# One-core embedding tower: evenly paced row gathers, and first-quarter ids broadcast to all partitions by DMA and compared as integers

## The chip, the cores and the metric

The kernel runs on one core of a Trainium2 chip. The metric is the device time of one execution in microseconds (us). A core has the matrix engine PE (its weight loads, PEld, overlap its matmuls), the vector engine DVE, the scalar engine ACT, the general engine POOL and the sync engine SP, each with its own instruction queue, and 16 DMA engines that all of them share.

## The reference

32 tables of 1,000 to 125,000 rows of 64 numbers (float32) are looked up with 512 × 32 ids. For each of the 496 pairs of fields the reference computes a bilinear product of the two embeddings, appends 16 dense columns, and runs three layers.

```python
e = jnp.stack([tbl_0[ids[:, 0]], ..., tbl_31[ids[:, 31]]], axis=1)      # 512 x 32 x 64
left = jnp.einsum('bpd,pde->bpe', e[:, idx_i, :], W)                    # 496 pairs, W is 64 x 64
z = jnp.sum(left * e[:, idx_j, :], axis=-1)
h = jnp.concatenate([z, dense_ctx], axis=1)
h = jnp.maximum(h @ W_top1 + b_top1, 0.0)
h = jnp.maximum(h @ W_top2 + b_top2, 0.0)
y = h @ W_top3
```

## The kernel before

The batch is worked in four quarters ("parts") of 128 rows. Two fields make a tile of 128 columns, so there are 16 tiles (NP). A row gather is one indirect DMA, issued by POOL (L404): it fetches one field's 128 rows of 64 numbers for a part, with the ids in SBUF as indices. A turn (`turn`, L624) transposes tiles on PE so that the 64 columns lie on the partitions; DVE copies the result from PSUM to `xt` (`take_turned`, L477).

The eight fields of the last four tiles (12 to 15) have small tables. For part 0 alone they are not gathered: their tables are loaded whole, DVE compares row numbers with ids into a matrix of ones and zeros (L469, eight compares), and PE multiplies the tables by it (`look_up`, L613; steps h12 to h15). For that the ids of the 128 rows must lie along the free axis of all partitions. The kernel before casts the 128 × 8 ids to float (L463) and spreads them with eight matmuls against an identity (`spread_ids`, L606).

The pair products are done in 32 groups of four units per part ("mains", 128 in all, counted here from 0 in the order in which they stand). A main written with the letter C ("column" group, L647) takes 16 matmul records on PE, DVE multiplies (L514, L518), and PE reduces (L661, steps r). One with the letter A, D or P ("row" group, L637) takes four matmul records; DVE multiplies (L496), and the sum over 64 numbers is made by ACT (L443, 16 instructions with an accumulator each), DVE (L553, steps s) or POOL (L417, five halvings, and L427). Each record of a matmul stands with a weight load on PEld.

The order of all of this is written out by hand in `ORDER`, one string per part: "27A" is group 27 as a row group for ACT, "t0-3" the turn of tiles 0 to 3, h a lookup, r reductions, f and z the folding of sums, a, b, c the three layers, "+" a step of the next part. PE and DVE run through it in this order. PE's results go through three PSUM slots (`left`); the semaphore `left_taken` counts DVE's takes.

POOL's queue holds first all gathers: 24 for part 0 (tiles 0 to 11) at once, then 32 for each further part, in pairs (one tile), pair j behind the take of main 3j/2 of the part before (`paced`, L342), and for parts 2 and 3 behind all mains of the part two earlier, whose buffer they take. Behind all gathers come the halvings for P groups. SP's queue holds the ids of the small tables (`hot_ids`, 4 KB), all ids (64 KB), the eight tables (256 KB each), the 32 weight tiles `w` (256 KB each; from the eleventh on each waits for gathers of part 0), the dense columns, and, behind the last lookup, the weights of the layers.

## Time and profile before

| | |
|---|---|
| three runs | median 306.12 us (304.10 to 309.34) |
| profiled execution | 304.67 us, of which the span from the first to the last instruction is 302.8 us |
| mean granted clock of PE | 0.881 |
| busy: PE, PEld | 238.7 us (79%), 151.3 us (50%) |
| busy: DVE, ACT, POOL | 193.5 us (64%), 183.6 us (61%), 146.8 us (48%) |

Busy times are those of the profiled execution. Matmuls are pipelined and the ends of their records are modelled, so a busy PE is not PE at its best. The span differs from one stage to the next: up to 45 us the gathers of part 0, the tables and the weights come in; then the mains run, with gathers beside them until 235 us; then mains without gathers, and the layers.

### The profile page before, as it was taken

What the parts mean: (1) busy time and instruction counts of PE and PEld (TensorE: products, weight loads), DVE (VectorE), ACT (ScalarE), POOL (GpSimd) and SP (SyncE); (2) the same over time, 40 slices, a digit from 0 to 9 for tenths busy, and PEclk for the clock granted to TensorE, in tenths of its full rate; (3) what the DMA queues carried; (4) which work ended last, traced back from release to release, by engine and by line L of the source; (5) the groups of instructions that cost most, each with busy time, mean ns of one, the idle gap of its engine ahead of it and who ended that gap; (6) DMA issues with size and microseconds to landing.
All of it is one profiled execution on the core that took longest, in us unless ns stands there. A gap on an engine that the chain in (4) does not pass through costs nothing.

```text
span 302.8 us, 6571 instructions
## 1 busy us (share of the span) xinstructions
PE 238.7 (79%) x2016; PEld 151.3 (50%) x2016; DVE 193.5 (64%) x245; ACT 183.6 (61%) x1669; POOL 146.8 (48%) x187
## 2 busy tenths in 40 slices
PE   4721198896865999388858997597988899999996
PEld 4610185653433666164445673154544565455685
DVE  5900016563672796465932995576476899999993
ACT  0000007446774997483566967467885789999980
POOL 5777306446637004454646207472664521588820
PEclk9955569599779599779977999579999999999999
DMA  6999726001001000010001001010100000000000
GB/s 204 372 363 278 227 70 219 18 17 29 18 16 26 5 2 16 17 22 21 17 17 29 11 1 25 13 26 10 28 21 17 9 3 2 2 1 2 2 2 0
DMA packets 11064, 16.52 MB, mean 55 GB/s; under 512 B 3715, under 2 KB 3718, under 8 KB 10902
## 3 DMA queue, kind: packets, MB, share of 16 engines
q1 hardware_dynamic: 7190, 12.17, 12.0%
q0 software_dynamic: 3840, 3.94, 5.9%
q8 instruction: 16, 0.26, 0.3%
q14 instruction: 18, 0.15, 0.2%
HBM read 16.10 MB, written 0.00 MB: 53 GB/s over the span
## 4 chain that ended last, share of the span: by engine, by line
PE 54%; issue 17%; DVE 15%; another core or an unknown queue 13%; DVEq 0%
PE left L637 18%; PE left L647 15%; PE zsum L661 6%; DVE prod_col L518 5%; PE left L620 5%; DVE prod_act L496 4%; PE left L713 3%; PE left L723 2%; PE left L628 2%; DVE prod_col L514 1%; DVE sums L553 1%; DVE prod_col L469 1%; PE left L732 1%; PE zsum L610 1%
## 5 line engine op out<-in xcount | busy, mean ns | idle before, releaser
L443 ACT ACTIVATE prod_act<-prod_act 128x64 f32<-128x64 f32 x832 | 174.8, 424 | 50.5 <-issue 26.3
L404 POOL DMA_INDIRECT rows<-tbl_dram,ids x120 | 113.6, 947 | 120.7 <-DVE prod_act L496 42.0
L443 ACT ACTIVATION_READ_ACCUMULATOR prod_act<-prod_act 128x1 f32 x832 | 161.8, 336 | 13.6 <-issue 13.4
L518 DVE TENSOR_TENSOR prod_col<-left,xt 128x256 f32<-128x256 f32 (+3 forms) x72 | 61.3, 862 | 58.3 <-remote 47.7
L637 PE MATMUL left<-w,xt 64*128 64x512 f32 x288 | 84.2, 679 | 17.0 <-DVE prod_col L518 8.9
L647 PEld LDWEIGHTS left<-xt,w 64*128 64x128 f32 x896 | 65.6, 209 | 33.1 <-issue 21.1
L647 PE MATMUL left<-xt,w 64*128 64x128 f32 x896 | 71.7, 300 | 10.4 <-issue 9.1
L496 DVE TENSOR_TENSOR prod_act<-left,rows 128x1024 f32<-128x1024 f32 x52 | 62.4, 1217 | 8.7 <-PE left L637 3.6
L637 PEld LDWEIGHTS left<-w,xt 64*128 64x128 f32 x288 | 27.1, 202 | 44.6 <-issue 15.1
L661 PE MATMUL zsum<-prod_col,selector 128*32 128x256 f32 x448 | 37.7, 396 | 5.3 <-issue 5.0
L417 POOL TENSOR_TENSOR prod_pool<-prod_pool 128x512 f32<-128x512 f32 (+4 forms) x50 | 30.3, 607 | 20.8 <-DVE prod_pool L496 17.6
L443 ACT ACT_TABLE_LOAD x1 | 1.3, 1283 | 46.4 <-DVE prod_act L496 46.4
L661 PEld LDWEIGHTS zsum<-prod_col,selector 128*32 128x32 f32 x448 | 13.1, 110 | 29.0 <-issue 22.1
L620 PE MATMUL left<-prod_col,z 128*64 128x128 f32 x64 | 9.5, 386 | 16.8 <-issue 15.9
L475 DVE COPY xt<-left 128x128 f32<-128x128 f32 x4 | 1.2, 292 | 28.1 <-remote 22.6
L620 PEld LDWEIGHTS left<-prod_col,z 128*64 128x64 f32 x64 | 6.9, 202 | 18.1 <-issue 18.1
L628 PE MATMUL left<-ident,rows 128*128 128x128 f32 x60 | 9.5, 291 | 5.0 <-DVE prod_col L518 3.9
L514 DVE TENSOR_TENSOR prod_col<-left,xt 128x256 f32<-128x256 f32 x32 | 13.3, 415 | 0.0
L496 DVE TENSOR_TENSOR prod_dve<-left,rows 128x1024 f32<-128x1024 f32 x10 | 12.2, 1217 | 0.4 <-PE left L637 0.4
L496 DVE TENSOR_TENSOR prod_pool<-left,rows 128x1024 f32<-128x1024 f32 x10 | 12.2, 1216 | 0.0
L553 DVE TENSOR_REDUCE sums<-prod_dve 128x16 f32<-128x1024 f32 x10 | 11.9, 1209 | 0.0
L713 PE MATMUL left<-z,w 128*128 128x256 f32 (+1 forms) x64 | 11.8, 335 | 0.0
(42 smaller groups left out, 105.6 us busy)
## 6 DMA issues: line engine op xcount, KB each, us to landing
w<-pair_w_dram SPq DMA_DIRECT2D x32, 256.0 KB, 2.8
rows<-tbl_dram,ids POOLq DMA_INDIRECT x120
z<-tbl_dram SPq DMA_DIRECT2D x4, 256.0 KB
w<-tbl_dram SPq DMA_DIRECT2D x4, 256.0 KB
w<-w_top_dram SPq DMA_DIRECT2D x1, 1024.0 KB
w<-w_top_dram SPq DMA_DIRECT2D x1, 512.0 KB
dense<-dense_t_dram SPq DMA_DIRECT2D x16, 2.0 KB
ids<-ids_dram SPq DMA_DIRECT2D x1, 64.0 KB, 2.1
```

What stands on the lines that cost most here:

```text
L404: pool.indirect_dma_start(out=rows[:, part % ROW_BUFS, n, h, :], out_offset=None, in_=a[f"tbl_{f}"], in_offset=bass.IndirectOffsetOnAxis(a ...
L417: pool.tensor_tensor(prod[:, :, :width], prod[:, :, :width], prod[:, :, width:2 * width], ALU.add).then_inc(pool_halved, 1)
L443: op = act.activation(p, p, ACT.Copy, accum_out=acc[:, k:k + 1])
L496: dve.tensor_tensor(out.rearrange("p (h j) d -> p h (j d)", h=2), slot(item).rearrange("p (h j) -> p h j", h=2), other.unsqueeze(1).to_bro ...
L514: op = dve.tensor_tensor(out[:, :, i, :], inp[:, :, i, :], xt[:, part % 2, n - 1:n + 1, :], ALU.mult)
L518: op = dve.tensor_tensor(out[:, :, i:i + count, :], inp[:, :, i:i + count, :], other, ALU.mult)
L620: mm = pe.matmul(slot(item)[D * h:D * h + D, :PB], hot_tables[i + h][:, k, :], hot[:, i + h, k, :], start=(k == 0), stop=(k == HOT_PER - 1 ...
L628: mm = pe.transpose(slot(item)[:, PB * i:PB * i + PB], rows[:, part % ROW_BUFS, n + i, :, :].rearrange("p h d -> p (h d)"), ident[:])
L637: mm = pe.matmul(slot(item)[:, BANK * half:BANK * half + BANK], xt[own, part % 2, n, :], w[own, g, :, :], start=True, stop=True)
L647: mm = pe.matmul(slot(item)[:, col:col + PB], w[own, g, i, :], xt[own, part % 2, moving_of(unit, half), :], start=True, stop=True)
L661: mm = pe.matmul(zsums(pair)[32 * s:32 * s + 32, :], selector[:, 30 - 2 * q:62 - 2 * q], prod_col[:, c % COL_BUFS, half, odd::2, :], start ...
L713: mm = pe.matmul(slot(item)[:, :n], w1[:, c, P * k:P * k + P], z[:, c, SPANS[i]], start=(c == 0), stop=(c == NZ - 1))
```

## The change

Five things are changed. (1) After the first 24 gathers (12 tiles), gather k stands behind the take of main int(0.9 k), one by one and not in pairs, and not before the mains of the part two earlier are done (`fetches`). (2) POOL's halvings stand at their mains, among the gathers. (3) The ids of the eight small fields come by a broadcast DMA onto all partitions (128 × 1024 integers, 512 KB, into the last buffer of `prod_act`) and are compared there as integers with the row numbers; casts and `spread_ids` are gone. (4) A turn is done in two halves of 64 rows, each with a transpose of 64 columns into its own PSUM bank; the copy puts the halves together. (5) `ORDER` and the order of the gathered tiles are new: 61 column, 52 ACT, 6 DVE and 9 POOL groups, where there were 56, 52, 10 and 10, and h15 stands behind three mains.

```diff
 ORDER = [
-    "h12 h13 h14 h15 27A t0-3 31C 24C 2A 30C r2 1C 0C r1 t8-11 3A 29C 17C 22A r2 12A 14C 16C 19C 20A r1 t4-7 r1 25A "
-    "23C 5A 9A r2 28D 6C 18A 7C r2 21C 13A 26A 11C 15A r2 s0.28 r1 8C 4C +t7-12 r1 10C",
-    "r1 t13-15 26A 19C 22A 29C r2 30C 15A f0 t4-6 18A 25A z0 17C 31C 8C r4 11C 28C 10D 2A r2 t0-3 27A 20A 9A 6C r2 "
-    "3A 23C 14C 7C 21C r2 4C 5A s1.10 1C 12A r4 16C 24C +t8-15 0C 13A",
-    "r1 30C 29C 23C r2 26A 17C 15A 28D r1 f1 22A z1 13A 10D 25A s2.10 r1 s2.28 r1 a0.3 a0.2 12A 3A 2A 31C a0.0 t0-7 "
-    "24D 19C 4C 27A r2 8C 21P 16C 0C r2 18A 5A 6C 1C a0.1 +t8-15 7D s2.24 20A 9A s2.7 b0 11P +12A +19C +23D r2 +2A "
-    "+20A +17C r1 +16D +31C +3A +22A r2 14P",
-    "15A t0-7 c0 29P 9A 30C 24P 1C r1 f2 z2 11P 5A 13A r2 25A 7P 8C 6C 4P r3 18A 21P 26A 0C 14P r2 s3.23 a1.2 a1.0 "
-    "a1.1 s3.16 r1 28D 27A 10D",
-    "a1.3 e3 y3 s3.28 s3.10 b1 d2 f3 z3 c1 a2.0 a2.1 a2.2 a2.3 b2 c2",
+    "h12 h13 h14 t0-2 30C 27A 0C h15 t7 24A 2A 31C 3A 11A r3 t3-6 28A 10C 5C 7C 25A r2 8C 1C 29A 6C r3 t8-11 9A 4C "
+    "21A 12C r1 19C 23A 16C r2 26C 13A 15C 17C r3 +t7-12 22C 18A 20C 14C",
+    "19C r2 21A 18A 25A r2 t4-6 26C 15C 8C 13A r1 f0 t13-15 17C z0 6C 23A 22C r4 11A 31C 29A r1 28A 9A 24A 27A r3 "
+    "t0-3 3A 16C 10C 12C 20C r1 7C 0C 30C r4 +t11-15 2A 5C 1C 4C +29A r3 +t8-10 +23A 14C",
+    "30C 17C 31C r3 22C 26C 18A 28A 15D f1 z1 21A 25A 13A r3 11A 19C 12D a0.1 s2.15 a0.3 t4-7 t0-3 2A 5C 9A 27A "
+    "s2.12 r1 a0.2 14D 8C 6C 20C r2 16C 10C 1C 7P 3A r3 +t11-15 24A 4P 0C",
+    "a0.0 t6-10 29A 31C 23A 30C r2 26D 21A s2.14 s3.26 18A b0 11A 25A 9A 3A r3 t0-5 7P 19C 12P 0C f2 z2 c0 15P 8C "
+    "14C 27A r3 24A 10P 1C 6C 4P r3 28A 20P 2A a1.0 16D 22P 17C 13A 5D",
+    "r3 s3.16 a1.2 a1.3 a1.1 e3 s3.5 y3 b1 f3 z3 d2 a2.0 a2.1 a2.2 a2.3 c1 b2 c2",
 ]
...
 GATHERS = [
-    [0, 1, 2, 3, 8, 9, 10, 11, 4, 5, 6, 7],
-    [7, 8, 9, 10, 11, 12, 13, 14, 15, 4, 5, 6, 0, 1, 2, 3],
-    [8, 9, 10, 11, 12, 13, 14, 15, 4, 5, 6, 7, 0, 1, 2, 3],
-    [8, 9, 10, 11, 12, 13, 14, 15, 0, 1, 2, 3, 4, 5, 6, 7],
+    [0, 1, 2, 3, 7, 4, 5, 6, 8, 9, 10, 11],
+    [7, 8, 9, 10, 11, 12, 4, 5, 6, 13, 14, 15, 0, 1, 2, 3],
+    [11, 12, 13, 14, 15, 8, 9, 10, 4, 5, 6, 7, 0, 1, 2, 3],
+    [11, 12, 13, 14, 15, 6, 7, 8, 9, 10, 4, 5, 0, 1, 2, 3],
 ]
 
 
+
+
+ROW_BUFS = 2
+AT_ONCE = 12
+PACE = 0.9
+
+
+def fetches():
+
+    out = {}
+    todo = [(part, n, h) for part in range(PARTS) for n in GATHERS[part] for h in range(2)][2 * AT_ONCE:]
+    last = 0
+    for k, (part, n, h) in enumerate(todo):
+        free = max(MAINS.index((part - ROW_BUFS, g)) for g in range(NG)) if part >= ROW_BUFS else 0
+        last = max(last, free, int(PACE * k))
+        out.setdefault(MAINS[last], []).append((part, n, h))
+    return out
...
+        hot_ids = prod_act[:, ACT_BUFS - 1, :, :].rearrange("p e d -> p (e d)").bitcast(I32)
...
-            sp.dma_start(hot_ids[:], a["hot_ids"]).then_inc(hot_ids_loaded, 16)
+            sp.dma_start(hot_ids, a["hot_ids"].to_broadcast([P, len(HOT_FIELDS) * PB])).then_inc(hot_ids_loaded, 16)
...
-            for part in range(PARTS):
-                if part >= ROW_BUFS:
-                    pool.wait_ge(left_taken, max(SLOT["main", part - ROW_BUFS, g] for g in range(NG)) + 1)
-                for j, n in enumerate(GATHERS[part]):
-                    if part:
-                        pool.wait_ge(left_taken, SLOT[("main",) + paced(part, j)] + 1)
-                    for h in range(2):
-                        f = FIELDS[2 * n + h]
-                        pool.indirect_dma_start(
-                            out=rows[:, part % ROW_BUFS, n, h, :], out_offset=None,
-                            in_=a[f"tbl_{f}"],
-                            in_offset=bass.IndirectOffsetOnAxis(ap=ids[:, part, f:f + 1].bitcast(U32), axis=0),
-                        ).then_inc(rows_loaded[part % ROW_BUFS][n], 16)
...
-            if HALVED:
-                pool.wait_ge(sums_zero, 1)
-            halved = 0
-            for i, (part, g) in enumerate(HALVED):
-                pool.wait_ge(left_taken, SLOT["main", part, g] + 1)
...
+
+            def fetch(part, n, h):
+                f = FIELDS[2 * n + h]
+                pool.indirect_dma_start(
+                    out=rows[:, part % ROW_BUFS, n, h, :], out_offset=None,
+                    in_=a[f"tbl_{f}"],
+                    in_offset=bass.IndirectOffsetOnAxis(ap=ids[:, part, f:f + 1].bitcast(U32), axis=0),
+                ).then_inc(rows_loaded[part % ROW_BUFS][n], 16)
...
+            for n in GATHERS[0][:AT_ONCE]:
+                for h in range(2):
+                    fetch(0, n, h)
+            pool.wait_ge(sums_zero, 1)
+            after = fetches()
+            for part, g in MAINS:
+                if WAY[part, g] == "P" or (part, g) in after:
+                    pool.wait_ge(left_taken, SLOT["main", part, g] + 1)
                 if WAY[part, g] == "P":
-                    if part >= 2:
-                        pool.wait_ge(folded, part - 1)
-                    last = prod.rearrange("p (h u o) d -> p h u o d", h=2, o=2)
-                    pool.tensor_tensor(sums_of(part, g), last[:, :, :, :, 0], last[:, :, :, :, 1], ALU.add
-                                       ).then_inc(pool_summed, 1)
+                    add_halves(part, g)
+                for at in after.get((part, g), []):
+                    fetch(*at)
...
-            dve.tensor_copy(row_cast[:], row_no[:]).then_inc(hot_casts, 1)
             dve.wait_ge(hot_ids_loaded, 16)
-            dve.tensor_copy(hot_cast[:], hot_ids[:]).then_inc(hot_casts, 1)
             for i in range(len(HOT_FIELDS)):
-                if i == 0:
-                    dve.wait_ge(hot_casts, 2)
-                if i % 4 == 0:
-                    dve.wait_ge(ids_spread, min(i + 4, len(HOT_FIELDS)))
-                dve.tensor_tensor(hot[:, i, :, :], spread(i).unsqueeze(1).to_broadcast([HOT_P, HOT_PER, PB]),
-                                  row_cast[:].unsqueeze(2).to_broadcast([HOT_P, HOT_PER, PB]), ALU.is_equal
+                own = hot_ids[:HOT_P, PB * i:PB * i + PB]
+                dve.tensor_tensor(hot[:, i, :, :], own.unsqueeze(1).to_broadcast([HOT_P, HOT_PER, PB]),
+                                  row_no[:].unsqueeze(2).to_broadcast([HOT_P, HOT_PER, PB]), ALU.is_equal
                                   ).then_inc(hot_made, 1)
...
-                dve.tensor_copy(xt[:, part % 2, n:n + count, :].rearrange("p n b -> p (n b)"), slot(item)[:, :PB * count]
-                                ).then_inc(left_taken, 1)
+                halves = slot(item).rearrange("p (h c) -> p h c", h=2)[:, :, :D * count]
+                dve.tensor_copy(xt[:, part % 2, n:n + count, :].rearrange("p n (h b) -> p h n b", h=2),
+                                halves.rearrange("p h (n b) -> p h n b", b=D)).then_inc(left_taken, 1)
 
...
-            def spread_ids():
-                pe.wait_ge(ident_ready, 1)
-                pe.wait_ge(hot_casts, 2)
-                for i in range(len(HOT_FIELDS)):
-                    pe.matmul(spread(i), hot_cast[:, i:i + 1].to_broadcast([P, HOT_P]), ident[:], start=True, stop=True
-                              ).then_inc(ids_spread, 1)
...
-                    mm = pe.transpose(slot(item)[:, PB * i:PB * i + PB],
-                                      rows[:, part % ROW_BUFS, n + i, :, :].rearrange("p h d -> p (h d)"), ident[:])
+                    for half in range(2):
+                        own = slice(D * half, D * half + D)
+                        mm = pe.transpose(slot(item)[:, BANK * half + D * i:BANK * half + D * i + D],
+                                          rows[own, part % ROW_BUFS, n + i, :, :].rearrange("p h d -> p (h d)"),
+                                          ident[own, own])
                 mm.then_inc(left_done, 1)
...
-            spread_ids()
+            pe.wait_ge(ident_ready, 1)
...
-    arrays["hot_ids"] = arrays["ids"][:PB, HOT_FIELDS]
+    arrays["hot_ids"] = arrays["ids"][:PB, HOT_FIELDS].T.reshape(1, -1)
```

## Rows read from the trace of the kernel before

**Rows 1.** The page: span, and the chain that ended last by engine

```profile
span 302.8 us, 6571 instructions
...
PE 54%; issue 17%; DVE 15%; another core or an unknown queue 13%; DVEq 0%
```

**Rows 2.** Waits: engine, line, releaser; us in total, times, longest us

```profile
DVE prod_col L518 <- remote: 47.7, 11, 7.0
```

**Rows 3.** Windows: us; busy (records) of PE, PEld, DVE, ACT, POOL; clock, DMA, GB/s

```profile
45.00:237.00 192.00, 155.35 (x1362) 95.84 (x1363) 120.81 (x145) 129.44 (x1150) 91.84 (x97) 0.88 0.11 26
...
237.00:291.00 54.00, 52.95 (x432) 29.97 (x430) 53.46 (x66) 51.01 (x492) 31.26 (x60) 1.00 0.01 2
```

**Rows 4.** Windows of gather bursts and of stretches without them

```profile
145.10:156.30 11.20, 7.61 (x62) 4.21 (x61) 5.81 (x7) 6.17 (x51) 7.25 (x8) 0.97 0.11 23
...
156.30:158.10 1.80, 1.58 (x11) 1.28 (x12) 1.80 (x4) 1.80 (x20) 0.32 (x1) 0.50 0.00 0
...
158.10:166.50 8.40, 7.04 (x62) 5.13 (x60) 2.98 (x4) 5.87 (x53) 5.35 (x6) 0.74 0.13 26
...
171.00:182.60 11.60, 11.60 (x168) 8.46 (x168) 11.60 (x17) 9.09 (x87) 0.30 (x1) 1.00 0.01 2
...
221.40:230.00 8.60, 6.53 (x64) 3.38 (x60) 4.23 (x6) 6.02 (x54) 5.33 (x6) 1.00 0.12 26
```

**Rows 5.** Timeline of PE: start us, us, instruction [idle before <-releaser]

```profile
37.53 6.40 PE L620 MATMUL left<-prod_col,w 128*64 128x128 f32 x63 [1.03 <-issue]
...
153.25 0.39 PE L647 MATMUL left<-xt,w 64*128 64x128 f32 x2 [1.03 <-issue]
...
154.69 0.39 PE L647 MATMUL left<-xt,w 64*128 64x128 f32 x2 [1.04 <-issue]
...
156.11 1.23 PE L647 MATMUL left<-xt,w 64*128 64x128 f32 x7 [1.04 <-issue]
...
229.63 0.70 PE L661 MATMUL zsum<-prod_col,selector 128*32 128x256 f32 x7 [0.34 <-issue]
```

**Rows 6.** Timeline of POOL: first and last gathers of bursts

```profile
32.54 0.95 POOL L404 DMA_INDIRECT rows<-tbl_dram,ids  x1 [0.30 <-issue]
...
116.16 0.94 POOL L404 DMA_INDIRECT rows<-tbl_dram,ids  x1 [18.38 <-DVE prod_act L496]
...
153.54 0.94 POOL L404 DMA_INDIRECT rows<-tbl_dram,ids  x1 [0.30 <-issue]
...
182.30 0.95 POOL L404 DMA_INDIRECT rows<-tbl_dram,ids  x1 [12.19 <-DVE prod_col L518]
...
221.05 0.95 POOL L404 DMA_INDIRECT rows<-tbl_dram,ids  x1 [2.37 <-DVE prod_col L514]
...
227.32 0.95 POOL L404 DMA_INDIRECT rows<-tbl_dram,ids  x1 [0.31 <-issue]
```

**Rows 7.** Timeline of DVE: first compares, first main, mains 87 and 88, the last

```profile
5.81 4.62 DVE L469 TENSOR_TENSOR prod_col<-zsum,row_cast 128x1024 f32<-128x1024 f32 x4 [2.31 <-PE zsum L610]
...
45.03 1.23 DVE L496 TENSOR_TENSOR prod_act<-left,rows 128x1024 f32<-128x1024 f32 x1 [0.78 <-PE left L637]
...
232.14 2.35 DVE L496 TENSOR_TENSOR prod_act<-left,rows 128x1024 f32<-128x1024 f32 x2
...
290.34 1.22 DVE L496 TENSOR_TENSOR prod_dve<-left,rows 128x1024 f32<-128x1024 f32 x1
```

**Rows 8.** DMA issues: queue, count, KB each, median us to landing

```profile
w<-pair_w_dram SPq DMA_DIRECT2D x32, 256.0 KB, 2.8
...
ids<-ids_dram SPq DMA_DIRECT2D x1, 64.0 KB, 2.1
...
hot_ids<-hot_ids_dram SPq DMA_DIRECT2D x1, 4.0 KB, 1.6
```

**Rows 9.** Lines by form: busy us, mean ns of one; idle before

```profile
L628 PE MATMUL left<-ident,rows 128*128 128x128 f32 x60 | 9.5, 291 | 5.0 <-DVE prod_col L518 3.9 <-issue 1.0
...
L553 DVE TENSOR_REDUCE sums<-prod_dve 128x16 f32<-128x1024 f32 x10 | 11.9, 1209 | 0.0
```

More of the change, by code:

```diff
@@ L168 @@
 GOES = {way: [at for at in MAINS if WAY[at] == way] for way in "CADP"}
-HALVED = [at for at in MAINS if WAY[at] in "PQ"]
 DVE_SUMS = [step[1:] for step in STEPS if step[0] == "sum"]
@@ L324, in slot @@
             return left[:, SLOT_OF[item], :]
-        def spread(i):
-            return (zsum, acc)[i // 4][:HOT_P, PB * (i % 4):PB * (i % 4) + PB]
         def zsums(pair):
@@ L340, in sums_of @@
             return a.rearrange("p (u h r) -> p h u r", u=GU, h=2)[:, :, :, 2 * q:2 * q + 2]
-        def paced(part, j):
-            ahead = [at for at in MAINS if at[0] == part - 1]
-            return ahead[3 * j // 2]
         def gathers(part, n):
@@ L373, in _ @@
                 if k >= 10:
-                    sp.wait_ge(rows_loaded[0][GATHERS[0][min((k - 10) // 2 + 1, HOT_FROM - 1)]], 32)
+                    sp.wait_ge(rows_loaded[0][GATHERS[0][min((k - 10) // 2 + 1, AT_ONCE - 1)]], 32)
                 sp.dma_start(w[:, g, :, :], a["pair_w"][g]).then_inc(w_loaded[g], 16)
@@ L419, in _ @@
                     halved += 1
-                    if width > D // 4 or WAY[part, g] == "P":
-                        pool.wait_ge(pool_halved, halved)
+                    pool.wait_ge(pool_halved, halved)
                     width //= 2
-                if WAY[part, g] == "P":
-                    if part >= 2:
-                        pool.wait_ge(folded, part - 1)
-                    last = prod.rearrange("p (h u o) d -> p h u o d", h=2, o=2)
-                    pool.tensor_tensor(sums_of(part, g), last[:, :, :, :, 0], last[:, :, :, :, 1], ALU.add
-                                       ).then_inc(pool_summed, 1)
+                if part >= 2:
+                    pool.wait_ge(folded, part - 1)
+                last = prod.rearrange("p (h u o) d -> p h u o d", h=2, o=2)
+                pool.tensor_tensor(sums_of(part, g), last[:, :, :, :, 0], last[:, :, :, :, 1], ALU.add
+                                   ).then_inc(pool_summed, 1)
+            for n in GATHERS[0][:AT_ONCE]:
[6 more added lines that the diff above has]
+                    pool.wait_ge(left_taken, SLOT["main", part, g] + 1)
+                if WAY[part, g] == "P":
+                    add_halves(part, g)
+                for at in after.get((part, g), []):
+                    fetch(*at)
         @block.scalar
@@ L545, in sum_rows @@
                     dve.wait_ge(folded, part - 1)
-                if WAY[part, g] == "D":
-                    dve.wait_ge(left_taken, SLOT["main", part, g] + 1)
-                    prod = prod_dve[:, GOES["D"].index((part, g)) % DVE_BUFS, :, :]
-                else:
-                    i = HALVED.index((part, g))
-                    dve.wait_ge(pool_halved, sum(2 if WAY[at] == "Q" else 5 for at in HALVED[:i + 1]))
-                    prod = prod_pool[:, i % POOL_BUFS, :, :D // 4]
+                dve.wait_ge(left_taken, SLOT["main", part, g] + 1)
+                prod = prod_dve[:, GOES["D"].index((part, g)) % DVE_BUFS, :, :]
                 dve.tensor_reduce(sums_of(part, g), prod.rearrange("p (h u o) d -> p h u o d", h=2, o=2), AXIS.X, ALU.add
```

13 lines of the change are left out of this document (5 added, 8 removed).

## Prediction

> **What bounds the kernel now.** Read first the span and the chain that ended last [rows 1]: PE holds half of it, but 17% is "issue" (an engine waited for nothing shown) and 13% "another core or an unknown queue", though there is one core. The list of waits [rows 2] says who pays: DVE lost 47.7 us in 11 waits, up to 7.0 us each, for a releaser that the trace cannot name. The table by stage [rows 3] says where: from 45 to 237 us DVE is busy 120.8 of 192 us; from 237 to 291 us, with hardly a gather left, 53.5 of 54.
>
> The bursts [rows 4] show the cause. A stretch with eight gathers holds 62 matmul records in 11.2 us, others with six 62 in 8.4 and 64 in 8.6 us: the same number, however long. A stretch without gathers holds 168 in 11.6 us. So some 62 matmuls and as many weight loads are in stock when a burst begins; when they are used up PE gets two records per 1.43 us (at 153.25, 154.69, 156.11), until shortly after the last gather [rows 5]. I read this as PE's instructions coming in over the DMA engines, behind the gathers' packets. The time from the last gather's end on POOL to PE's return grows with the burst [rows 5, 6]: 229.63 − 228.27 = 1.36 us after six, 156.11 − 154.48 = 1.63 after eight, 37.53 − 33.49 = 4.04 after the first 24. That is some 0.15 us a gather over POOL's pitch of 1.25 us (221.05 to 227.32 in five steps). A gather thus blocks instructions for about 1.40 us.
>
> The gather phase, from the first main group at 45.03 to the end of main 86 (counting from 0) at 232.2 [rows 7], is 187.2 us, and adds up so: 96 gathers × 1.40 = 134.4; two pauses of POOL, 18.38 and 12.19 us long [rows 6] (the old pacing puts a quarter's 32 gathers behind 23 mains), 30.6; the rest, 22.2, is the refilling of the stock. Behind it, 41 mains take 232.2 to 291.56 [rows 7], 59.4 us, or 1.45 a main; the end takes 302.8 − 291.6 = 11.2.
>
> **The change, part by part.**
>
> *Even gathers.* After the first 24, gather k follows main int(0.9 k), so 1.11 a main in place of 1.33. Parts 1 to 3 fetch behind mains 0 to 27, 31 to 56, and 65 to 85, with a bunch of four at 31 and of ten at 65; mains 28 to 30 and 57 to 64, eleven, have none. The number does not fall: 134.4 us stay. The eleven cost 11 × 1.45 = 15.9. Unknown is the refilling. Below: 0, if the room between two gathers is used as it comes. Above: as now, 22.2 us for 69 mains with gathers, 0.32 each, × 75 = 24. I take 16: nearer to the row there is, but less, because the long stalls that are in the 22.2 also let the granted clock fall (0.50 behind the burst of eight, against 1.00 in the pause [rows 4]), and single gathers should leave shorter ones. Phase: 134.4 + 15.9 + 16 = 166.3 (150.3 to 174.3), against 187.2 now. DVE, with 120.8 us of work in the stage as it is now, and ACT, with 129.4 [rows 3], both fit into that; ACT is what comes next if more were gained.
>
> Each single gather now waits for the take of its own main, and everything later on POOL waits behind it: the gathers after it, and the adds. That costs nothing while the rows come well before their turns: part 1's turn of tiles 7 to 12 stands behind main 27, its gathers behind mains 0 to 9; part 3's first turn stands behind main 92, its gathers behind 65. The nearest is some ten mains, or 15 us. The cover goes only if POOL falls back by that much, which the ten at main 65 (14 us) don't do against 27 mains.
>
> *The mains behind it* are 42 instead of 41, × 1.45 = 60.9. The new mix (61 column, 52 ACT, 6 DVE, 9 POOL groups for 56, 52, 10, 10) drops four reductions of 1.21 us on DVE [rows 9] and adds five column groups' reductions on PE; I take the two as equal (at ±5). POOL's adds now stand among its gathers, but the first of them (main 91) comes after the last gather (85), so none waits for the other.
>
> *The first eight ids.* Removed: two casts, 16 matmul records and 16 loads of spreading. Added: a 512 KB broadcast in place of 4 KB, at the head of SP's queue, so the ids, the tables and the weights stand behind it, and POOL's first gather waits for the ids. Landing took 1.6 us for 4 KB, 2.1 for 64 KB and 2.8 for 256 KB [rows 8]: per 512 KB 2 × 1.2 = 2.4 us more, or by the 64 KB row 0.5 × 512 / 60 = 4.3; nothing, if the transfers overlap fully. I take 1.9 for the gathers, near the 256 KB row; the whole blocked time of 24 gathers, which ends at 37.53 now [rows 5], ends at 39.4. The compares can start at about 5, not 5.81 [rows 7]: no loss, but no gain, since PE has no instructions anyway. Of the stock at the start, 16 records went to spreading; now they go to lookups. And h15's 32 records move behind three mains. From 37.53 PE made up 63 lookups in 6.4 us [rows 5], to 43.9; now some 15 are left ahead of the first turn: 4.9 us less, then about 1 us for the turn and its copy. First main on PE: 39.4 + 1.5 + 1 = 41.9, 2 us earlier; h15 returns as 3.3 us of PE work behind 0C, mostly under DVE's first three mains. Stage: −1 (−3 to +1.5). The last weights (w_top), which SP holds until h15 is taken, start some 5 us later; they are wanted only behind main 78.
>
> The compares now read both inputs from SBUF, where one came from PSUM. Four take 4.62 us [rows 7], so the eight 9.2, beside POOL's first gathers. If each made POOL wait, the stage would lose up to 9.2 us; I take 0, since the trace shows nothing of the kind, and keep 9.2 as a rival.
> The Trainium skill speaks against this edit (SBUF — State Buffer, Who interferes with whom): a vector operation with two SBUF inputs shares a locked port with a GpSimd instruction that reads SBUF. No operation in this trace pairs the two; by that rule the sum would be the rival's, by the rows it is the forecast's.
>
> *Turns by halves.* 60 transposes of 128 columns [rows 9] become 120 of 64, on two row halves as the mains use. If they cost nothing, 9.5 us of PE are freed, half of it beside DVE's work; against it, 60 more matmuls and 60 more loads have to be fetched, one stock's worth. I take 0 (−4 to +3). The copies move as many elements.
>
> *Sum.* Start 45.0 − 1 = 44.0; phase 166.3; later mains 60.9; end 11.2: span 282.4. This execution took 304.67 for a span of 302.8, so 1.9 more: 284.3. The median of the runs, 306.12, lies 0.5% above that execution: **285 us**.
>
> **Rivals.**
>
> *Nothing is gained (same).* DVE takes two ACT groups in 2.35 us [rows 7]; at that pace 0.9 main is 1.06 us, less than POOL's 1.25, and gathers follow each other as in a burst. PE starves, mains stop, and the refilling is as now or more, plus stalls behind the bunch of ten (14 us). With refilling at 24 instead of 16, and half of the ten gathers' 14 us lost besides: 285 + 8 + 7 = 300, to 308 if all of it and the start's +1.5 are. For it: all 96 gathers still have to pass. Against: fewer gathers a main. The same time comes out if the stalls are not instruction fetch at all.
> The Trainium skill (Runtime: NRT & Kernel Launch, Instruction fetch mechanics) calls the cost of fetching the next block mostly hidden. The trace disagrees as far as my reading of its 47.7 us holds; by that sentence this rival would be the likeliest.
>
> *Slower.* Fetching may need a quiet time after each gather before it starts again. Bursts pay it once for six or eight gathers, single ones each time. PE's return 1.36 us after a burst of six [rows 5, 6], less 6 × 0.15, leaves 0.46 us that would be such a time. 83 single gathers × 0.46 = 38, less the 16 taken: 285 + 22 = 307; at 0.6, 319. It decides when the time a gather blocks, with all that follows, passes some 1.85 us against 1.40 + 0.17 taken. For it: the stock is full only after pauses of two us. Against: in the 1.8 us from 156.3 PE ran 11 records and had 62 more in stock for the burst behind [rows 4], so fetching is fast once it runs.
>
> *Compares lock out gathers:* each of the eight holds one gather back by up to its 1.15 us, so the 24 gathers, and with them PE's return, end up to 9.2 us later. At 8 of these, 293. Against: PE would still have its stock, and the weights, which wait for the rows, are no later than PE.
>
> *Full relief:* refilling at 0, 269; less if the bunches too are covered by the stock. ACT's 129 us and DVE's 121 in a phase of 150 leave room for it.
>
> **How the numbers follow.** Forecast (270 to 292) 0.55; compares 0.08; nothing gained (295 to 308) 0.17; slower (307 to 330) 0.12; full relief (below 270) 0.08. The likeliest's own range is 270 to 292; 268 to 308 leaves out some 0.05 below and 0.12 above. Faster than 300 (2%, about what a measurement of this kernel can tell from no change): 0.55 + 0.08 + 0.08 + 0.03 = 0.74; slower than 312: 0.1; between: 0.16.
>
> **What would show it.** The list of waits: DVE's unnamed waits of 47.7 us fall to 25 to 30, in more and shorter pieces. The phase from the first main to the last gather is 160 to 175 us. Mean granted clock rises from 0.881. POOL's gathers stand 1.5 to 2 us apart, with one burst of ten at about two thirds of the phase, behind which PE starves for 5 us or more. First matmul of a main at 41 to 43 us; first gather at 5 to 6. I am wrong if PE dribbles at one record per 0.7 us between single gathers, if the first gathers stretch beyond 1.25 us beside the compares, or if the phase stays at 187.

## The result, and the profile after

| | median, us | range | against the kernel before, beside it |
|---|---|---|---|
| kernel before | 307.61 | 304.10 to 309.34 | |
| changed kernel | 301.07 | 298.81 to 304.37 | ratio 0.9791 (95%: 0.9745 to 0.9837) |

The change gains 2.1% (1.6 to 2.6% by the interval), 6.5 us, where 21 were forecast. The profiled execution took 299.51 us, its span is 297.7, against 282.4 forecast.

The page of the changed kernel, span and chain (answers to [rows 1]), then PE's turns (to [rows 9]) and the landing of the broadcast of the ids (to [rows 8]):

```profile
span 297.7 us, 6854 instructions
...
PE 68%; issue 15%; DVE 6%; another core or an unknown queue 4%; DMA 4%; POOL 2%; SPq 0%; DVEq 0%
...
L620 PE MATMUL left<-ident,rows 64*128 64x64 f32 x120 | 7.6, 240 | 4.7 <-DMA rows<-tbl_dram,ids 3.8
...
prod_act<-hot_ids_dram SPq DMA_DIRECT2D x1, 512.0 KB, 4.1
```

Its waits (to [rows 2]; us in total, times, longest us):

```profile
DVE prod_col L520 <- remote: 44.3, 8, 15.3
DVE xt L481 <- remote: 18.3, 4, 7.1
DVE prod_act L498 <- remote: 11.4, 3, 8.5
```

The row that the prediction rested on fell from 47.7 to 44.3 only, and its longest wait grew from 7.0 to 15.3. What DVE waited for without a name ("remote") is 74 us in the three rows, as in the kernel before, where xt (22.6) and h (3.9) join the 47.7. Part of that belongs to the start, with its first 24 gathers: behind it, DVE's nameless waits are 55 us in the kernel before (from 45 us on) and 50 in the changed one (from 50 us on).

Its timeline of POOL (to [rows 6]), the first gathers, the pause and the burst at two thirds, and the last gather:

```profile
5.39 1.73 POOL L400 DMA_INDIRECT rows<-tbl_dram,ids  x1 [3.83 <-DMA ids<-ids_dram]
...
11.81 1.96 POOL L400 DMA_INDIRECT rows<-tbl_dram,ids  x1 [0.30 <-issue]
14.07 0.94 POOL L400 DMA_INDIRECT rows<-tbl_dram,ids  x1 [0.30 <-issue]
...
159.56 0.94 POOL L400 DMA_INDIRECT rows<-tbl_dram,ids  x1 [0.30 <-issue]
172.53 0.94 POOL L400 DMA_INDIRECT rows<-tbl_dram,ids  x1 [12.03 <-DVE prod_col L520]
...
187.50 0.94 POOL L400 DMA_INDIRECT rows<-tbl_dram,ids  x1 [0.30 <-issue]
...
227.05 0.94 POOL L400 DMA_INDIRECT rows<-tbl_dram,ids  x1 [2.20 <-DVE prod_col L516]
```

For 12 us POOL waits for a row buffer to come free; then 13 gathers go out in a row, from 172.53 to 187.50. What that does to PE (to [rows 5]) and DVE (to [rows 7]):

```profile
46.63 1.98 PE L610 MATMUL left<-prod_col,w 128*64 128x128 f32 x15 [1.72 <-issue]
...
186.86 0.37 PE L640 MATMUL left<-xt,w 64*128 64x128 f32 x1 [0.84 <-issue]
...
191.08 0.82 PE L640 MATMUL left<-xt,w 64*128 64x128 f32 x5 [1.03 <-issue]
```

```profile
4.92 9.17 DVE L470 TENSOR_TENSOR prod_col<-prod_act,row_no 128x1024 f32<-128x1024 int32 x8 [1.51 <-DMA prod_act<-hot_ids_dram]
...
50.25 2.36 DVE L498 TENSOR_TENSOR prod_act<-left,rows 128x1024 f32<-128x1024 f32 x2 [1.01 <-PE left L630]
...
191.29 2.35 DVE L520 TENSOR_TENSOR prod_col<-left,xt 128x1024 f32<-128x1024 f32 x2 [15.32 <-remote]
```

PE gets one to three records at a time and is back only at 191.08, and DVE stands still for 15.32 us. The gathers are anything but single: taking starts more than 2 us apart as the border, five of the 96 paced ones stand alone, and the others come in bursts of 3 to 8, with this one of 13.

The windows up to the last gather's end and behind it tell most about all that follows (columns as in [rows 3]). Before:

```profile
0.00:235.92 235.92, 175.38 (x1502) 112.13 (x1503) 133.27 (x164) 129.09 (x1149) 114.43 (x127) 0.85 0.23 69
235.92:302.80 66.88, 63.28 (x515) 39.21 (x513) 60.18 (x81) 54.56 (x523) 32.32 (x61) 1.00 0.01 2
```

After:

```profile
0.00:227.99 227.99, 163.98 (x1542) 107.60 (x1544) 127.74 (x159) 127.67 (x1150) 117.62 (x127) 0.85 0.25 74
227.99:297.70 69.71, 67.12 (x624) 43.60 (x620) 61.62 (x86) 54.38 (x522) 29.04 (x54) 1.00 0.01 2
```

The gathers end 7.9 us earlier, with 5.5 us less of DVE's work done by then; what is left takes 2.8 us more.

### The profile page after: what moved, and what is told of

Read it like the earlier page. It is cut to its first block, busy times and chain, and to the rows that moved or that the text cites. A ratio compares the mean times of both kernels' runs of the same rounds, so it can differ in the third digit from the quotient of the medians.

```text
span 297.7 us, 6854 instructions
## 1 busy us (share of the span) xinstructions
PE 231.1 (78%) x2160; PEld 151.2 (51%) x2160; DVE 189.4 (64%) x243; ACT 182.0 (61%) x1669; POOL 146.7 (49%) x181
## 3 DMA queue, kind: packets, MB, share of 16 engines
q0 software_dynamic: 3840, 3.94, 6.3%
## 4 chain that ended last, share of the span: by engine, by line
PE 68%; issue 15%; DVE 6%; another core or an unknown queue 4%; DMA 4%; POOL 2%; SPq 0%; DVEq 0%
PE left L640 25%; PE left L630 22%; PE zsum L654 9%; PE left L706 4%; PE left L716 2%; DMA rows<-tbl_dram,ids 2%; DVE prod_act L498 2%; POOL rows L400 2%; PE left L610 2%; DVE prod_col L520 2%; PE left L620 2%; DMA ids<-ids_dram 1%; PE zsum L680 1%; PE left L725 1%
## 5 line engine op out<-in xcount | busy, mean ns | idle before, releaser
L449 ACT ACTIVATION_READ_ACCUMULATOR prod_act<-prod_act 128x1 f32 x832 | 162.6, 322 | 11.7 <-issue 11.3
L640 PE MATMUL left<-xt,w 64*128 64x128 f32 x976 | 85.8, 302 | 28.6 <-issue 24.0
L640 PEld LDWEIGHTS left<-xt,w 64*128 64x128 f32 x976 | 74.8, 208 | 53.2 <-issue 38.3
L520 DVE TENSOR_TENSOR prod_col<-left,xt 128x1024 f32<-128x1024 f32 (+3 forms) x77 | 66.6, 884 | 53.5 <-remote 44.3
L630 PE MATMUL left<-w,xt 64*128 64x512 f32 x268 | 75.7, 669 | 2.1 <-DVE prod_col L516 2.0
L654 PE MATMUL zsum<-prod_col,selector 128*32 128x256 f32 x488 | 33.9, 384 | 3.1 <-issue 3.1
L654 PEld LDWEIGHTS zsum<-prod_col,selector 128*32 128x32 f32 x488 | 14.2, 109 | 22.9 <-issue 10.3
L481 DVE COPY xt<-left 128x512 f32<-128x512 f32 (+4 forms) x15 | 10.2, 686 | 21.0 <-remote 18.3
L610 PE MATMUL left<-prod_col,w 128*64 128x128 f32 x64 | 7.3, 344 | 18.1 <-issue 18.1
L610 PEld LDWEIGHTS left<-prod_col,w 128*64 128x64 f32 x64 | 5.6, 175 | 19.5 <-issue 19.5
L706 PEld LDWEIGHTS left<-z,w 128*128 128x128 f32 x64 | 10.3, 203 | 4.0 <-DVE prod_act L498 2.6
L620 PE MATMUL left<-ident,rows 64*128 64x64 f32 x120 | 7.6, 240 | 4.7 <-DMA rows<-tbl_dram,ids 3.8
```

The source lines that it names most:

```text
L449: op = act.activation(p, p, ACT.Copy, accum_out=acc[:, k:k + 1])
L520: op = dve.tensor_tensor(out[:, :, i:i + count, :], inp[:, :, i:i + count, :], other, ALU.mult)
L610: mm = pe.matmul(slot(item)[D * h:D * h + D, :PB], hot_tables[i + h][:, k, :], hot[:, i + h, k, :], start=(k == 0), stop=(k == HOT_PER - 1 ...
L620: mm = pe.transpose(slot(item)[:, BANK * half + D * i:BANK * half + D * i + D], rows[own, part % ROW_BUFS, n + i, :, :].rearrange("p h d - ...
L630: mm = pe.matmul(slot(item)[:, BANK * half:BANK * half + BANK], xt[own, part % 2, n, :], w[own, g, :, :], start=True, stop=True)
L640: mm = pe.matmul(slot(item)[:, col:col + PB], w[own, g, i, :], xt[own, part % 2, moving_of(unit, half), :], start=True, stop=True)
```

## The experiments

The kernel before ran beside each group of runs: its median was 308.5 to 308.9 us beside most, 301.4 beside early10, part09, swap10, rows64, pload and swap11. Across that border ratios are compared as well as times. "Product" in the expectations means a main. nogather, half, spload, rows64 and pload are one execution each.

**1. Is it the gathers at all?** nogather fetches all 16 pairs once, at the start, and half drops every second paced gather:

```
nogather: - after = fetches()        + after = {}     (every part uses rows[:, 0])
          - for n in GATHERS[0][:AT_ONCE]:   + for n in GATHERS[0][:AT_ONCE] + [12, 13, 14, 15]:
half:       for k, (part, n, h) in enumerate(todo):
          +     if h: continue
```

> The changed kernel, in which parts 1 to 3 use the rows gathered for part 0: all 16 pairs of tiles are gathered once at the start (32 gathers, not 24), and the 96 paced gathers are left out. Theory of the prediction (each gather holds back the fetch of PE's and ACT's instructions for about 1.4 us): without them the middle runs at the 1.35 us a product that the last 42 products take, so 124 products x 1.35 to 1.45 = 167 to 180 us, plus a start of about 50 and an end of 14, plus 2 around the span: 233 to 246 us, and VectorE's waits for PE fall from 44 us to under 12. Rival 1 (the waits are PE's own work, its clock or its matmuls, and have nothing to do with gathers): 295 to 305 us. Rival 2 (instructions are fetched too slowly anyhow, and gathers only add to it): 255 to 275 us.

Measured: 239.8 us, span 238.0. DVE's nameless waits did not fall under 12, but all 31 us lie before 53.5 us, in the start with its 32 gathers; behind that there is none. The gathers are the cause, and rivals 1 and 2 of this expectation fall.

> The changed kernel without every second paced gather (of each pair of tiles in parts 1 to 3 the second is left out; its rows are zeros or those of part 0), so 48 gathers stand at every second product or so. If a stock of fetched instructions covers a single gather (the prediction's theory): 1.4 us blocked of each 2.9 us leaves 1.5 us for the instructions of two products, so nearly all of the waits go: within 8 us of the kernel with no paced gather at all. If each gather costs the same wherever it stands (no stock): half way between that kernel and 301, about 268 to 272 us.

Measured: 243.49 us, 3.7 above nogather: a gather every 2.8 us on average is nearly free. The base is a little unfair, as nogather has eight gathers more at its start. Against a kernel with the same start and no paced gather that blocks (pload below, 229.53), 48 gathers cost 14 us, 0.3 each; with all 96, at the pace of 1.0 (pace10 below, 283.37), the other 48 cost 40 more, 0.8 each. Behind 50 us DVE has one nameless wait left, 6.9 us, and it ends at 142.62, behind the longest burst, seven gathers that wait for a row buffer until 132.28. That is what a stock of instructions would do; the stock itself no trace shows.

**2. The pace.** oldpace puts the old rule back, pace10 and pace11 change one constant:

```
oldpace: - last = max(last, free, int(PACE * k))
         + ahead = [at for at in MAINS if at[0] == part - 1]
         + last = max(last, free, MAINS.index(ahead[3 * GATHERS[part].index(n) // 2]))
pace10:  - PACE = 0.9   + PACE = 1.0        pace11: + PACE = 1.1
```

> The changed kernel with one line put back: gathers go by the old rule, in pairs after three products for two pairs, counted in the part before, in place of one after each 0.9 product. If the even spacing carries the gain (the prediction's theory, which gave it most of 20 us): 306 to 314 us. If the even spacing is given back (the bunches that remain at the row buffers' release and behind POOL's sums cost what the pairs cost): 299 to 304 us. If the spacing hurts: under 298 us.

Measured: 310.06 us, ratio 1.0121 (1.0038 to 1.0203). So the even spacing is worth 9.0 us by time (10 by ratio), and all else in the change loses 1.2% (0.4 to 2.0).

> The changed kernel with PACE 1.0 in place of 0.9: gather k is released by product k, so that no gather of part 2 or 3 stands ready before its row buffer is free (at 0.9 some ten are released together there). If what the prediction missed is the bunches that are left (the bunch of 13 about 172 to 188 us keeps VectorE idle for 15 us): 288 to 296 us. If a gather costs the same in a bunch and alone, so that only their number counts: 298 to 304 us.

Measured: 283.37 us, ratio 0.9206 (0.9154 to 0.9258). One constant, and 17.7 us more than the change itself brought, more also than either expectation had. At 1.0 hardly a gather stands ready before its row buffer is free, and the bursts are of 8 at most. The same windows for pace10:

```profile
0.00:229.92 229.92, 178.26 (x1726) 115.89 (x1728) 145.67 (x181) 140.85 (x1292) 124.50 (x139) 0.89 0.25 74
229.92:281.80 51.88, 49.32 (x438) 32.44 (x434) 44.01 (x63) 39.47 (x381) 22.62 (x42) 1.00 0.01 2
```

The last gather ends at 229.92, no earlier than at 0.9 (227.99). But by then DVE has done 145.7 us of work, not 127.7, and 17.8 us less is left. POOL's gaps of over 2 us between paced gathers, less the pitch of 1.25, sum to 66 us here and 67 in the changed kernel. I read it so: it is the same gathering time, but there two pauses (5.77 and 12.03 us) use up gaps while PE has all it needs, and then PE starves through a burst.

**3. The bunch.** In ten10 and early10 ten gathers go out at product 66, with a gap behind them or none; part09 has 0.9 within a part but nothing ahead of its buffer:

```
ten10:   + at = 66 if 66 <= k < 76 else int(PACE * k)                (PACE = 1.0)
early10: + last = max(last, free, k if k < 66 else max(66, k - 9))
part09:  + last = max(last, free, 32 * (k // 32) + int(PACE * (k % 32)))   (PACE = 0.9)
```

> The kernel with PACE 1.0 in which ten gathers (66 to 75) are all released by product 66, as the pace of 0.9 did by product 65, and nothing else. Theory (a bunch outlasts the stock of fetched instructions, and what PE loses in it isn't given back): ten gathers in a row take 12.5 us, the stock lasts about 6, and of the six left some is won back in the gap of nine products that follows: 287 to 292 us, with VectorE idle for 5 us or more in one piece about 165 to 180 us. Rival (only the number of gathers counts, the gap gives all back): 282 to 285 us.

Measured: 287.9 us, ratio 0.9355 (0.927 to 0.944): 4.5 us for the bunch, and the wait is there in one piece:

```profile
183.65 2.35 DVE L521 TENSOR_TENSOR prod_col<-left,xt 128x1024 f32<-128x1024 f32 x2 [13.82 <-remote]
```

So some 9 of the 13.8 us are made up elsewhere. The rival, that the gap gives all back, falls.

> PACE 1.0 with ten gathers released by product 66, as in ten10, but with no gap behind them: every later gather also stands nine products earlier (k - 9), as in the changed kernel, whose last is released by product 85 or so. If it is this that the changed kernel lost: the 4.5 us of the bunch, and nine products that no longer stand between gathers, where they cost about 0.45 us of fetching, but behind them at 1.35 us, 9 x 0.9 = 8 us: 292 to 298 us. If only the bunch costs: 286 to 289 us.

Measured: 288.74 us, ratio 0.9583 (0.9505 to 0.9661): 5.4 us above pace10 by time, where only the bunch was to cost, but 3.8% or 11.6 us by ratio, where the gap was to cost too. Its windows:

```profile
0.00:218.20 218.20, 161.67 (x1562) 104.75 (x1562) 128.82 (x159) 125.74 (x1153) 117.61 (x127) 0.88 0.26 77
218.20:287.50 69.30, 65.92 (x600) 42.53 (x600) 60.54 (x84) 54.17 (x520) 29.01 (x54) 1.00 0.01 2
```

The last gather ends 11.7 us earlier than in pace10, but 17.4 us more is left behind it: gathers that end early give back what they gain. How much more than in ten10 is lost without the gap stays open, between 1 and 7 us.

> PACE 0.9 counted anew from each part's first product (32 x part + 0.9 x k), so that the spacing within a part is that of the changed kernel, but nothing waits for a row buffer and comes in a bunch; after each part a gap of three products. If the bunches and the products behind the last gather made the loss: the last gather stands at 91, not 95, 4 x 0.9 = 3.6 us, 284 to 289 us. If the closer spacing itself outruns the fetch: 293 to 300 us.

Measured: 289.6 us (its four executions 287.0 to 291.7), ratio 0.9591 (0.9468 to 0.9714): nearer to the first expectation, 6.2 us above pace10 by time, 11.9 by ratio. So each of the two, the gathers standing ahead and the closer spacing, takes a part of the 17.7 us; how it divides stays open, since between calls the two ways of comparing differ.

**4. The start.** hold10 keeps the paced gathers back by three products, psum10 puts the compares' second operand into PSUM:

```
hold10:  - int(PACE * k)   + 3 + int(PACE * k)                      (PACE = 1.0)
psum10:  + row_ps = acc[:HOT_P, :HOT_PER].bitcast(I32)
         + dve.tensor_copy(row_ps, row_no[:])
         - row_no[:].unsqueeze(2)   + row_ps.unsqueeze(2)           (PACE = 1.0)
```

> The kernel with PACE 1.0, each paced gather three products later (3 + k in place of k). There, products 0 and 1 are taken while the first 24 gathers still run, and the two gathers that they release prolong the time in which PE's lookups come one by one, to 45.7 us. Theory: PE's lookups come back 2.5 us earlier (43.2), and the whole ends 1.5 to 3 us earlier: 280.5 to 282 us. Rival (what isn't gathered there is gathered later at the same cost): 283 to 284 us.

Measured: 280.94 us, ratio 0.9166 (0.9074 to 0.9257). The time is as expected (2.4 us less than pace10), but the ranges of the ratios overlap. In the trace the mechanism is there: PE's lookups run again from 42.79 us (43.2 expected, 45.65 in pace10).

> The kernel with PACE 1.0, in which the row numbers of the compares are first copied to PSUM, so that each compare reads one operand from SBUF, not two. In the changed kernel the first four gathers beside the compares take 1.73 to 1.97 us on GpSimd, and 0.95 later. Theory (two SBUF operands of VectorE keep GpSimd from the memory): all gathers take 0.95, the first 24 end 3.7 us earlier, and the whole 2 to 4 us earlier: 279 to 281.5 us. Rival 1 (the gathers are slow there for another reason, their cold code or the loads beside them): still 1.7 to 2.0 us each, 283 to 284 us. Rival 2 (gathers faster, but the lookups behind them don't come earlier): 282.5 to 284 us.

Measured: 283.2 us, ratio 0.9214 (0.9128 to 0.93). The first gathers of psum10:

```profile
5.35 1.10 POOL L401 DMA_INDIRECT rows<-tbl_dram,ids  x1 [3.79 <-DMA ids<-ids_dram]
6.76 0.94 POOL L401 DMA_INDIRECT rows<-tbl_dram,ids  x1 [0.30 <-issue]
```

The compares' two SBUF operands did hold POOL up: 1.73 to 1.97 us become 1.10 and 0.94. Yet the whole gains nothing (rival 2): the gathers now block PE earlier, from about 13 us on, and PE, back at 39.34 and not 45.65, still has to do 32 lookups late, ahead of its fourth product, which starts at 47.36 us (47.33 in pace10).

**5. The other parts alone**, on the kernel before: b_ids has the broadcast and the compares as integers, b_halves the half turns.

```
b_ids:    - sp.dma_start(hot_ids[:], a["hot_ids"])   (spread_ids and the casts left out)
          + sp.dma_start(hot_ids, a["hot_ids"].to_broadcast([P, len(HOT_FIELDS) * PB]))
b_halves: - mm = pe.transpose(slot(item)[:, PB * i:PB * i + PB], rows[:, ...], ident[:])
          + for half in range(2): mm = pe.transpose(..., rows[own, ...], ident[own, own])
```

> The kernel before with one part of the change alone: the eight ids of the first quarter by a broadcast DMA, compared as integers, and the spreading by PE left out (16 fewer matmuls). Prediction: the start 1 us earlier, 306 to 308 us. What the changed kernel's trace showed: the start gains nothing, for the first four gathers lose 3.7 us beside the compares: 307 to 311 us. Rival (the earlier compares let PE fetch and finish its 128 lookups before the gathers block it): 295 to 303 us.

Measured: 308.42 us, ratio 1.0043 (0.9974 to 1.0112). No gain; the rival of an earlier return of PE falls.

> The kernel before with one part of the change alone: a turn of a pair of tiles as two 64x64 transposes per tile, not one of 128x128, copied in the same number of copies. Prediction: the 60 turns are worth 1.9 us (9.5 against 7.6 us of PE): 305 to 308 us beside a kernel before at about 307.5. Rival (more instructions through a fetch that is already the bound, 60 more transposes and loads): 308 to 313 us.

Measured: 307.71 us, ratio 1.0007 (0.995 to 1.0065). Nothing either way. The loss of 1.2% in oldpace, which holds both, is then left to the new order with its mix, to POOL's sums standing among the gathers, or to how the parts meet; that was not tried.

**6. What in a gather blocks?** The prediction said its packets. spload has SyncE bring as many rows by plain transfers, pload has GpSimd do so in its own queue, and rows64 halves each paced gather (the rows they bring are not those asked for, or are left out):

```
spload: + sp.dma_start(rows[:, p % ROW_BUFS, n, h, :], a[f"tbl_{FIELDS[2 * n + h]}"][:P, :])
pload:  + pool.dma_start(rows[:, part % ROW_BUFS, n, h, :], a[f"tbl_{f}"][:P, :])
rows64: - out=rows[:, ...], ap=ids[:, part, f:f + 1]   + out=rows[own, ...], ap=ids[own, part, f:f + 1]
```

> The changed kernel, in which each paced gather of parts 1 to 3 is replaced, at the same product, by a plain DMA of SyncE of the first 128 rows of the same table (as many rows and bytes into the same place, other rows). If what blocks the instructions is a gather by GpSimd (its descriptors, its queue): 240 to 250 us, as without gathers. If any transfer of 128 rows of 256 B stands in their way: 290 to 303 us.

Measured: 229.24 us, even under the range, and below nogather, which has eight gathers more at the start.

> The changed kernel, in which the paced gathers bring 64 rows each (the first 64 of a part; the others are zeros or stale), not 128, at the same places. If a gather blocks the instructions by its rows (half as many, 0.7 us): about the kernel with half of the gathers, 242 to 255 us. If it blocks by being issued, whatever it brings: 290 to 303 us.

Measured: 298.04 us; a gather of 64 rows takes POOL 0.90 us and one of 128 rows 0.94, and blocks nearly as much.

> The changed kernel, in which each paced gather of parts 1 to 3 is replaced, at the same place of GpSimd's queue, by a plain DMA of GpSimd of the first 128 rows of the same table (the same bytes into the same place, other rows, no ids). If it is the issue by GpSimd that holds the instructions back, indirect or not: 290 to 303 us. If only the indirect form does: 228 to 246 us.

Measured: 229.53 us. The page of pload, then the same queue's row on the page of the changed kernel:

```profile
span 227.7 us, 6854 instructions
...
q0 software_dynamic: 3840, 3.94, 6.4%
...
ACT 75%; PE 9%; issue 7%; DMA 5%; POOL 2%; DVE 1%; SPq 0%; ACTq 0%
...
L401 POOL DMA_DIRECT2D rows<-tbl_dram x96 | 51.3, 539 | 65.8 <-DVE prod_col L524 37.4
```

```profile
q0 software_dynamic: 3840, 3.94, 6.3%
```

The same queue carries the same 3840 packets and 3.94 MB, and behind the start nothing is blocked: from 50 us on DVE has no nameless wait, PE runs through, and ACT becomes the bound. So it is neither the bytes nor the queue nor that GpSimd issues them, but the indirect gather. (The plain ones also read rows that lie in sequence; that the addresses matter wasn't separated, but rows64 speaks against it.)

**7. How far does it go?** hold105 is hold10 with PACE 1.05; swap10 (on hold10) and swap11 (on pace11) issue a product's gathers ahead of POOL's own sums:

```
swap10, swap11: - if WAY[part, g] == "P": add_halves(part, g)
                  for at in after.get((part, g), []): fetch(*at)
                + if WAY[part, g] == "P": add_halves(part, g)
```

> The changed kernel with PACE 1.1. A theory that comes from the runs so far: a gather blocks 1.4 us wherever it stands, and between gathers a product needs about 0.45 us of fetching, so that the stretch with gathers is 96 x 1.4 + 0.45 for each of its products, and each product that the pace puts inside it costs 0.45 us there and not the 1.35 us of the stretch after. From 1.0 to 1.1 some 9 to 10 products move in: 9 us less, 273 to 276 us. Rival 1 (1.0 was better only for the bunch of ten, and there is none left to take away): 282 to 285 us. Rival 2 (the last gathers now come late: they stand only two products ahead of the turns that need them): 284 to 292 us, with PE's turns waiting for gathers in part 3.

Measured: 280.42 us, ratio 0.9192 (0.9068 to 0.9317): the theory's 273 to 276 failed, and neither rival's range holds the time. Near the end of pace11 stands what rival 2 named:

```profile
227.65 0.88 DVE L534 TENSOR_SCALAR h<-left,b 128x256 f32<-128x256 f32 x2 [3.20 <-remote]
...
233.72 2.36 DVE L498 TENSOR_TENSOR prod_act<-left,rows 128x1024 f32<-128x1024 f32 x2 [2.94 <-DMA rows<-tbl_dram,ids]
```

> PACE 1.05 and the paced gathers three products later: the holding back that took 2.5 us off PACE 1.0, and half of the way to 1.1. If the two gains add: 5 products x 0.9 = 4.5 us off 280.9, 275 to 278 us. If the holding back and the slower pace give the same thing twice (both only move gathers later): 279 to 281 us.

Measured: 285.54 us, ratio 0.9317 (0.9213 to 0.942), slower than both expectations: the last nine gathers go out in a row behind one of POOL's sums, from 222.06 to 232.07 us, and DVE waits 5.37 us in one piece at 235 us.

> PACE 1.0, three products later (hold10, 280.9 us), and GpSimd issues the gathers of a product before it sums a product of its own, not after. In hold10 and the slower paces the last gathers pile up behind GpSimd's sums. If the piles cost: 277 to 280 us. If the gathers only change places with the sums: 280 to 282 us.

Measured: 278.67 us, ratio 0.9243 (0.9158 to 0.9328): less by time, not by ratio, so not told apart from hold10.

> PACE 1.1 (280.4 us) with GpSimd's gathers of a product ahead of its sums. In PACE 1.1 VectorE waited 2.9 us for a gather's rows and 3.2 and 2.0 us for PE near the end, where gathers pile up behind the sums. If these piles kept it from its forecast: 274 to 278 us. If the last gathers are late by the pace itself: 279 to 283 us.

Measured: 275.91 us, ratio 0.9181 (0.9109 to 0.9252), within the expectation by time. Its windows:

```profile
0.00:229.04 229.04, 178.12 (x1760) 114.70 (x1760) 153.40 (x189) 148.71 (x1371) 124.15 (x139) 0.91 0.26 74
229.04:274.20 45.16, 41.79 (x402) 27.89 (x400) 35.76 (x54) 31.42 (x301) 22.54 (x42) 1.00 0.01 2
```

Again the gathers end at 229 us, and still more of DVE's work, 153.4 us, is done by then. By ratio all of pace10, pace11, hold10, swap10 and swap11 lie at 0.917 to 0.924 and can't be told apart; any of them beats both kernels by a wide margin, pace10 with one constant.

## Why the prediction was wrong, point by point

**The step that failed** is "Even gathers", the term of the refilling: "I take 16", bounded at 24. From 50.25 us, where the mains run steadily, to the take of main 85, at which the last gather goes out (227.05), are 176.8 us. By the prediction's own sum that is 92 gathers × 1.40 = 128.8, the two pauses 17.8 (15.9 was taken for the mains without gathers), and a rest of 30.2. Four gathers went before. With a start that runs steadily 6.2 us later than 44.0, the phase ends at 227.0 instead of 210.3: 16.7 us, which is all of the miss of 15.3 and more. Of these, 14.2 are the rest (30.2 in place of 16), 1.9 the pauses, and 0.6 the start, less the four gathers that it holds. The mains behind it took 227.0 to 283.8, 56.8 us for 60.9, and the end 13.9 for 11.2.

**Why the rest was above its upper bound.** The bound was the old kernel's rest, 22.2 us, carried over by the main, and that row was read short. The old phase was closed at 232.2 us with all 96 gathers in it, but three of them come later:

```profile
232.48 0.95 POOL L404 DMA_INDIRECT rows<-tbl_dram,ids  x1 [0.30 <-DVE prod_col L518]
...
234.98 0.94 POOL L404 DMA_INDIRECT rows<-tbl_dram,ids  x1 [0.30 <-issue]
```

With 93 × 1.40 the old rest is 26.4 us, 0.38 for each of the 69 mains with gathers, and the bound 28.7, near what was measured; the mains behind cost (59.4 − 4.2) / 41 = 1.35 each, just as the 42 of the changed kernel do (56.8 / 42). The 16 below the bound rested on gathers being single. They weren't, and the rest came out at 30.2 us, 0.42 for each of 72 mains: even spacing as it was done here made it no smaller.

The rival "nothing is gained" named this, down to its time (300; 301 measured): products at 1.06 us outrun POOL's 1.25, and the ten at main 65 starve PE. I weighed that at 0.17, and in the forecast looked at the bunch only for rows that come late. The bunch itself costs 4.5 us where a gap follows (ten10), and 5 to 12 where none does (early10). It isn't all of it: pace10 has no burst above 8, and from 49.40 us, its fourth main, to the end of the take of main 95 at 221.89 the same working leaves 172.5 − 90 × 1.40 = 46.5 us for 93 mains, 0.50 each. So in neither trace did the room between gathers bring the rest below what it was. What pace10 gains, as I read it, is another thing: ten more mains stand among the gathers, where one adds some 0.4 to 0.5 us, and not behind them at 1.35 or more. (These are estimates, as the rest holds whatever else the mains and POOL wait for; carried on to a pace of 1.1, such a sum failed, as pace11 shows.)

**What was right:** that the gathers bound the kernel (nogather, half), that gathers far enough apart cost little (half: 0.3 us each), and that spacing pays (oldpace, pace10). That pace10's 283.4 us lies beside the 285 forecast is luck: by the forecast's own terms a pace of 1.0, with gathers behind 95 mains, one main without and 32 behind, comes to 44.0 + 134.4 + 1.45 + 20.3 + 46.4 + 11.2 = 258 us of span, and it took 281.8. ACT does come next once the gathers no longer block (pload).

**The reason given was wrong in its carrier:** "PE's instructions coming in over the DMA engines, behind the gathers' packets". The 1.40 us is the pitch at which PE gets its few records within a burst (188.26, 189.69, 191.08 in the burst of 13), not the price of every gather, and the same packets on the same queue without the indirection block nothing, and half the rows block nearly as much. That what is held back are instructions is still an inference: from the stock, and from PE waiting for nothing that the trace names.

**The start:** forecast −1, range up to +1.5. The first gather came at 5.39 (5 to 6 was expected), 1.8 us later than before where 1.9 was taken. But the first matmul of a main came at 19.67 us, not at 41 to 43: with its lookups ahead of the block, PE made the work of three mains between the gathers, and was then held with h15's lookups until 46.63. From the fourth main, at 50.25, the mains run steadily. That compares don't hold gathers up, "I take 0", was wrong in the trace: four gathers lost 3.7 us. The Trainium skill (SBUF — State Buffer, Who interferes with whom) had said so of two SBUF operands against a GpSimd instruction that reads SBUF, and 1.73 to 1.97 against 0.95 us, and psum10's 0.94, agree. In the end it was worth nothing (psum10: 283.2 against 283.4).

**Half turns at nothing, the ids at −1 us:** the first holds within 0.7% (b_halves, 0.995 to 1.0065); of the second nothing is seen (b_ids, 0.9974 to 1.0112, where −1 us would be 0.9967); PE's turns fell from 9.5 to 7.6 us.

**"Mostly hidden":** the Trainium skill says that of the cost of going from one block of instructions to the next (Runtime: NRT & Kernel Launch, Instruction fetch mechanics). Where no indirect gather runs, pload from 50 us on agrees, without a nameless wait of DVE; beside the gathers the changed kernel's 50 us of them from there on disagree, if they are that fetch.

**Expected to show it and did not:** the row of nameless waits at 25 to 30 us (44.3, of which 29.0 behind the start, where xt's 18.3 now join it; 25 for both in pace10), a clear rise of the mean granted clock from 0.881 (0.885; pace10 0.909), gathers 1.5 to 2 us apart, a phase of 160 to 175 us from the first main on (176.8 from the fourth main alone). The sign of being wrong that did show is the first gathers beside the compares, longer than 1.25 us. The burst of ten at two thirds of the phase came, as 13.

## What to carry to other kernels

When a resource is paced by the progress of the work that it slows, look for every other gate on the same queue: a pace that runs ahead of a buffer's release turns into a pause and a burst, and both cost. Count not only when the paced work ends but how much else is done by then: here seven kernels (the changed one, pace10, part09, hold10, psum10, swap10, swap11) end their last gather at 228 to 230 us, and what sets their times, 276 to 301 us, is the work left behind it. (In the other runs with 96 gathers it ends between 218 and 236.) Before settling on a mechanism, swap the suspected instruction for a plain one with the same bytes on the same queue.

## What was not expected of the hardware

An indirect gather on GpSimd slows PE and ACT by something other than its traffic: 96 of them cost 301.07 − 229.53 = 72 us in the changed kernel (one execution of pload), while 96 plain transfers on the same queue, with the same packets, left PE and ACT running. ACT's waits for nothing shown between its sums are 26.0 us in the changed kernel and 6.6 in pload. On POOL the gather takes 0.94 us for 128 rows and 0.90 for 64, the plain transfer 0.54. What the two forms do differently inside the chip no run here shows.
